# First attention of a four-stage stack: each head of a pair in its own 64 partitions, and a new order of its matmuls

## The diff under test

In the first attention alone, head 0 of a unit takes partitions 0 to 63 of the query and key tiles and head 1 takes 64 to 127: 32 of data, one for the maxima, 31 of zeros. Matmuls by rows and by keys contract over the 64 partitions of their head. Since the row pass now contracts over the maxima's partition as well, that one is set to zero by a small DMA with each load; a unit is loaded by seven DMAs, not three. The order on TensorE becomes row, keys, row, values, twice per step, with heads alternating between neighbours. In both attentions the order of the row items alternates between the heads, the key tiles' constant is set one head at a time, and TensorE waits for that ahead of its first row.

```diff
-WIDE = [m for m in ROWS if m[3] == CH]
-SLIM = [m for m in ROWS if m[3] < CH]
+WIDE = [m for two in zip(*[[m for m in ROWS if m[3] == CH and m[0] == a] for a in range(2)]) for m in two]
+SLIM = [m for two in zip(*[[m for m in ROWS if m[3] < CH and m[0] == a] for a in (1, 0)]) for m in two]
 ROWS = [m for two in zip(WIDE, SLIM) for m in two]
...
-    KR = 3 * HD
-    LOADS = 7 if exact else 3
+    KR = 3 * HD if exact else HD
+    KEPT = KR if exact else 2 * HD
+    LOADS = 7
+    WIDTH = 2 if exact else 1
...
-        qs = [a_.sb(f"qs{u}", [P, 2, SEQ], DT) for u in range(SLOTS)]
-        ks = [a_.sb(f"ks{u}", [P, 2, SEQ], DT) for u in range(SLOTS)]
+        qs = [a_.sb(f"qs{u}", [P, WIDTH, SEQ], DT) for u in range(SLOTS)]
+        ks = [a_.sb(f"ks{u}", [P, WIDTH, SEQ], DT) for u in range(SLOTS)]
...
+        def head(a, rows):
+            return (slice(0, rows), a) if exact else (slice(2 * HD * a, 2 * HD * a + rows), 0)
+
+        def row_of(a):
+            return (slice(KR, KR + 1), a) if exact else (slice(2 * HD * a + KR, 2 * HD * a + KR + 1), 0)
...
+                    else:
+                        for a in range(2):
+                            for dst, first in ((qs[u], 0), (ks[u], D)):
+                                sp.dma_start(dst[2 * HD * a:2 * HD * a + HD, 0, :],
+                                             QK[0, bass.ds(first + row0 + a * HD, HD), bass.ds(b0, SEQ)]
+                                             ).then_inc(s_ld[u], 16)
+                            rows, at = row_of(a)
+                            sp.dma_start(qs[u][rows, at, :], ks[u][KR + 1:KR + 2, 0, :]).then_inc(s_ld[u], 16)
...
-                    pool.wait_ge(s_init, 1 + u)
-                    nc.gpsimd.memset(ks[u][KR:KR + 1, :, :], MS).then_inc(s_init, 1)
+                    for a in range(2):
+                        rows, at = row_of(a)
+                        if not exact:
+                            pool.wait_ge(s_zero[u], 4)
+                        pool.wait_ge(s_init, 1 + 2 * u + a)
+                        nc.gpsimd.memset(ks[u][rows, at, :], MS).then_inc(s_init, 1)
...
-                    last = nc.tensor.matmul(pS[:, slot, 0:w], qs[u][0:KR, a, i * P:(i + 1) * P],
-                                            ks[u][0:KR, a, half * CH:half * CH + w],
+                    rows, at = head(a, KEPT)
+                    last = nc.tensor.matmul(pS[:, slot, 0:w], qs[u][rows, at, i * P:(i + 1) * P],
+                                            ks[u][rows, at, half * CH:half * CH + w],
                                             start=True, stop=not diag)
...
-                    for a in range(2):
-                        last = nc.tensor.matmul(pA[:, n % 2, a, 0:w], ks[u][0:KR + 1, a, j * P:(j + 1) * P],
-                                                qs[u][0:KR + 1, a, q0:q0 + w], start=True, stop=True)
+                    for a in (lead, 1 - lead):
+                        rows, at = head(a, KR + 1 if exact else KEPT)
+                        last = nc.tensor.matmul(pA[:, n % 2, a, 0:w], ks[u][rows, at, j * P:(j + 1) * P],
+                                                qs[u][rows, at, q0:q0 + w], start=True, stop=True)
...
+                        for i in range(2):
+                            lead = 1 - ROWS[rows_at(n)[2 * i][1]][0]
+                            if turn and i == 0:
+                                next_keys(r, u, n + 2, more, lead)
+                                turn_maxima(*unit(r, u, 1))
+                            for by, idx in items[2 * i:2 * i + 1]:
+                                row_item(*unit(r, u, by), idx)
+                            if not (turn and i == 0):
+                                next_keys(r, u, n + 2 + i, more, lead)
+                            for by, idx in items[2 * i + 1:2 * i + 2]:
+                                row_item(*unit(r, u, by), idx)
+                            times_v(r, u, n + i)
+
+                pe.wait_ge(s_init, 1 + 2 * SLOTS)
                 for idx in range(NROW):
                     row_item(0, 0, idx)
...
                         for buf in (qs[u], ks[u]):
-                            nc.vector.memset(buf[:, :, :], 0.0).then_inc(s_zero[u], 1)
+                            for a in range(2):
+                                nc.vector.memset(buf[2 * HD * a + HD:2 * HD * (a + 1), 0, :], 0.0).then_inc(s_zero[u], 1)
```

More of the change, by code:

```diff
@@ L560, in load @@
                     row0, b0 = (g % PER_BATCH) * (2 * HD), (g // PER_BATCH) * SEQ
[L561 to L565, removed]
+                    if exact:
+                        for p, row, kp in [(0, 0, 0), (0, HD, 1), (1, 2 * HD, 0)]:
+                            for dst, part, first in ((qs[u], p, 0), (ks[u], kp, D)):
+                                sp.dma_start(dst[row:row + HD, :, :],
+                                             QK[part, bass.ds(first + row0, 2 * HD), bass.ds(b0, SEQ)]
+                                             .rearrange("(a d) n -> d a n", a=2)).then_inc(s_ld[u], 16)
+                    else:
[6 more added lines that the diff above has]
+                            sp.dma_start(qs[u][rows, at, :], ks[u][KR + 1:KR + 2, 0, :]).then_inc(s_ld[u], 16)
                     sp.dma_start(vt[u][:, :, :],
@@ L573, in put_maxima @@
                     for a in range(2):
-                        sp.dma_start(qs[u][KR:KR + 1, a, :],
+                        rows, at = row_of(a)
+                        sp.dma_start(qs[u][rows, at, :],
                                      mT[QT * a:QT * (a + 1), u % 2, :]).then_inc(s_row[u], 16)
@@ L618, in _ @@
                     for u in range(SLOTS):
-                        sp.wait_ge(s_zero[u], 2)
+                        sp.wait_ge(s_zero[u], 4)
                 for u in range(3):
@@ L638, in _ @@
                 for u in range(SLOTS):
-                    if not exact:
-                        pool.wait_ge(s_zero[u], 2)
-                    pool.wait_ge(s_init, 1 + u)
-                    nc.gpsimd.memset(ks[u][KR:KR + 1, :, :], MS).then_inc(s_init, 1)
+                    for a in range(2):
+                        rows, at = row_of(a)
+                        if not exact:
+                            pool.wait_ge(s_zero[u], 4)
+                        pool.wait_ge(s_init, 1 + 2 * u + a)
+                        nc.gpsimd.memset(ks[u][rows, at, :], MS).then_inc(s_init, 1)
                 pool.sem_inc(s_rs, 16)
@@ L688, in turn_maxima, with keys @@
                     nc.tensor.transpose(pS[0:2 * QT, (u * USES + NROW) % 2, 0:P], mm_[:, :], identf[:, :]).then_inc(s_s, 1)
-                def keys(r, u, n):
+                def keys(r, u, n, lead=0):
                     c, j, q0, w, first, final = KEYS[n]
@@ L714, in times_v, with next_keys @@
                     last.then_inc(s_pv, 1)
+                def next_keys(r, u, n, more, lead):
+                    if n < NKEY:
+                        keys(r, u, n, lead)
+                    elif more >= 1:
+                        keys(*unit(r, u, 1), n - NKEY, lead)
                 def step(r, u, more):
@@ L719, in step @@
                         items = [i for i in rows_at(n) if i[0] <= more]
-                        if n == NKEY // 2 and more >= 1:
-                            turn_maxima(*unit(r, u, 1))
-                        for i in range(2):
-                            for by, idx in items[i:i + 1]:
-                                row_item(*unit(r, u, by), idx)
[L725 to L732, removed]
+                        turn = n == NKEY // 2 and more >= 1
+                        if exact:
+                            if turn:
+                                turn_maxima(*unit(r, u, 1))
+                            for i in range(2):
+                                for by, idx in items[i:i + 1]:
+                                    row_item(*unit(r, u, by), idx)
+                                next_keys(r, u, n + 2 + i, more, 0)
+                            for by, idx in items[2:]:
+                                row_item(*unit(r, u, by), idx)
+                            times_v(r, u, n)
+                            times_v(r, u, n + 1)
+                            continue
+                        for i in range(2):
+                            lead = 1 - ROWS[rows_at(n)[2 * i][1]][0]
+                            if turn and i == 0:
+                                next_keys(r, u, n + 2, more, lead)
+                                turn_maxima(*unit(r, u, 1))
+                            for by, idx in items[2 * i:2 * i + 1]:
+                                row_item(*unit(r, u, by), idx)
+                            if not (turn and i == 0):
+                                next_keys(r, u, n + 2 + i, more, lead)
+                            for by, idx in items[2 * i + 1:2 * i + 2]:
+                                row_item(*unit(r, u, by), idx)
+                            times_v(r, u, n + i)
+                pe.wait_ge(s_init, 1 + 2 * SLOTS)
                 for idx in range(NROW):
```

(1 more changed line is left out.)

## The computation

```python
# x: (4, 1024, 512), 16 heads of 32; L0 attention in bfloat16, L1 attention in float32
def _L0_attn_ref(x, W_qkv, b_qkv, W_out, b_out):
    q, k, v = jnp.split(x @ W_qkv + b_qkv, 3, axis=-1)          # each to (batch, head, token, 32)
    coef = jnp.einsum('bhqd,bhkd->bhqk', q_h, k_h) / scale
    coef = jnp.where(causal[None, None], coef, -inf)
    attn = jax.nn.softmax(coef, axis=-1)
    return jnp.einsum('bhqk,bhkd->bhqd', attn, v_h) ... @ W_out + b_out

x = x + _layernorm(_L0_attn_ref(_layernorm(x), ...))
x = x + _layernorm(_L0_ffn_ref(_layernorm(x), ...))
x = x + _layernorm(_L1_attn_ref(_layernorm(x), ...))
x = x + _layernorm(_L1_ffn_ref(_layernorm(x), ...))
```

## The kernel as it stood

| | |
|---|---|
| median of three runs | 3333.86 us |
| lowest to highest | 3328.64 to 3334.98 us |
| the profiled execution's own time | 3335.92 us |
| its span | 3334.2 us |
| mean granted TensorE clock | 0.935 |
| TensorE, VectorE, ScalarE, GpSimd busy over the span | 85%, 61%, 43%, 28% |
| first attention | about 185 to 712 us of the span |
| second attention | about 1692 to 2340 us of the span |

### Its profile

The page is one execution under the profiler, slowest core; times in us unless marked ns, Lnnn a source line. Parts: engine busy times, 40 slices in busy tenths (PEclk is TensorE's granted clock), DMA queues, the critical chain, the costliest instruction groups (busy, mean ns, idle before and its releaser), DMA issues. The chain is left out here.

```text
span 3334.2 us, 52360 instructions
## 1 busy us (share of the span) xinstructions
PE 2832.8 (85%) x16808; PEld 1304.5 (39%) x16808; DVE 2030.4 (61%) x4130; ACT 1445.3 (43%) x2105; POOL 931.2 (28%) x1108
## 2 busy tenths in 40 slices
PE   5768888859999999299979999999565999898898
PEld 2323333324444444144423333333233446665343
DVE  5668888844554443233346666665585676765885
ACT  3436666642222232134325555555366115664232
POOL 2422212212233333134321111111375002231762
PEclk8879999989999999699979999999787999999899
DMA  4221211221111200322233222321686216987642
GB/s 144 87 56 42 46 45 42 50 73 26 38 51 48 54 14 13 154 77 90 101 95 75 65 65 70 75 65 43 189 285 229 89 35 234 308 292 254 210 133 101
DMA packets 236778, 347.21 MB, mean 104 GB/s; under 512 B 97511, under 2 KB 131943, under 8 KB 228048
## 3 DMA queue, kind: packets, MB, share of 16 engines
q1 hardware_dynamic: 220256, 307.60, 30.0%
q0 software_dynamic: 15360, 30.26, 3.1%
q10 hardware_dynamic: 1008, 7.34, 0.6%
HBM read 242.78 MB, written 122.16 MB: 109 GB/s over the span
## 5 line engine op out<-in xcount | busy, mean ns | idle before, releaser
L792 DVE TENSOR_REDUCE b_mx<-b_pS 128x1 f32<-128x512 f32 (+3 forms) x1536 | 788.4, 553 | 269.0 <-PE b_pS L675 203.7
L757 ACT ACTIVATE b_pt<-b_pA 128x1024 bf16<-128x1024 f32 (+7 forms) x768 | 580.1, 808 | 522.7 <-PE b_pA L697 516.2
L675 PE MATMUL b_pS<-b_ks,b_qs 96*128 96x512 bf16 (+7 forms) x1536 | 487.7, 340 | 110.4 <-DVE b_mx L792 64.8
L654 POOL TENSOR_SCALAR_AFFINE_SELECT b_pt<-b_pt 128x256 bf16<-128x256 bf16 (+1 forms) x512 | 201.9, 406 | 960.3 <-ACT b_pt L757 960.1
L711 PE MATMUL b_pO<-b_pt,b_vt 128*33 128x512 f32 (+7 forms) x2304 | 382.8, 439 | 0.2
L697 PE MATMUL b_pA<-b_qs,b_ks 97*128 97x512 f16 (+7 forms) x1536 | 370.8, 327 | 3.6 <-ACT b_pt L757 3.5
L2204 PE MATMUL m_pG<-m_xT,we 128*128 128x512 f16 x1536 | 344.1, 381 | 7.2 <-DMA m_xT<-xnt 7.2
L1289 PE MATMUL d_pG<-d_xT,Wg 128*128 128x512 bf16 x1408 | 314.7, 382 | 20.4 <-DVE d_xT L1451 19.7
L675 PEld LDWEIGHTS b_pS<-b_ks,b_qs 96*128 96x128 bf16 (+1 forms) x1536 | 148.2, 97 | 457.3 <-DVE b_mx L792 339.6
L1301 PE MATMUL d_pY<-Wd,d_hT 128*128 128x512 f16 x1056 | 232.8, 379 | 5.0 <-POOL d_hT L1382 5.0
L679 PE MATMUL b_pS<-identb,mask_qk 128*128 128x128 bf16 x1024 | 229.7, 225 | 0.0
(11 more groups left out here) (283 smaller groups left out, 3894.8 us busy)
## 6 DMA issues: line engine op xcount, KB each, us to landing
qk<-a_qk SPq DMA_DIRECT2D x24, 1024.0 KB, 4.1
b_qs<-qk SPq DMA_DIRECT2D x128, 128.0 KB, 2.8
b_ks<-qk SPq DMA_DIRECT2D x128, 128.0 KB, 3.0
ot<-b_ot SPq DMA_DIRECT2D x128, 128.0 KB
m_ws<-in_L_ffn_Wg SPq DMA_DIRECT2D x64, 256.0 KB, 4.4
m_ws<-in_L_ffn_Wu SPq DMA_DIRECT2D x64, 256.0 KB, 4.6
m_ws<-in_L_ffn_Wd SPq DMA_DIRECT2D x64, 256.0 KB, 5.5
yb<-m_ye SPq DMA_DIRECT2D x64, 256.0 KB, 4.3
```

The costliest lines, as they stand in the source:

```text
L654: nc.gpsimd.affine_select(out=diag, in_=diag, compare_op=ALU.is_ge, fill=0.0, base=0, pattern=[[0, 2], [1, P]], channel_multiplier=-1).the ...
L675: last = nc.tensor.matmul(pS[:, slot, 0:w], qs[u][0:KR, a, i * P:(i + 1) * P], ks[u][0:KR, a, half * CH:half * CH + w], start=True, stop=n ...
L757: nc.scalar.activation(pt[:, n % RINGP, :, 0:w], pA[:, n % 2, :, 0:w], ACT.Exp, scale=scale).then_inc(s_exp, 1)
L792: nc.vector.tensor_reduce(mx[:, half, a, i:i + 1], pS[:, (u * USES + idx) % 2, 0:w], AX.X, ALU.max).then_inc(s_mx, 1)
```

## Timing with the edit

Change in run time: +5.3%.

The changed kernel takes 3505.8 us, median of four runs (3503.1 to 3509.0), against 3331.25 us for the kernel before on the same chip: a ratio of 1.0531, 95% interval 1.0519 to 1.0544, about 175 us slower. My range ended at 3380 us.

What follows compares the result with a forecast made beforehand. The prediction took VectorE's maxima and its waits for two refilled pS buffers as the bound, not TensorE. Sum: 3333.9 - 3 (rows queueing less) + 4 (starts) + 0 (second attention), about 3335 us, range 3314 to 3380.

Steps and rivals of the forecast that it cites:

- What bounds the stage: First attention's steady state: VectorE, 83% busy, waits for two pS buffers to be refilled, 2.0 us a unit; TensorE not short.
- TensorE's 87% falls, perhaps to 65%: First attention: overlapping row and key matmuls lower TensorE's busy share, mostly off the path; 0.1 us a unit, -3 us.
- The loss that I named: First attention: TensorE, less busy, drops to the 0.5 clock level; some 2 us a unit, near 3400 us; slower overall 0.35.
- The row order: First attention: same wide rows behind slim ones in the new order, so VectorE's 2.0 us wait a unit stays.
- the starts: Starts of both attentions: sixteen smaller clears, four more DMA issues and the wait for constants add about 4 us.
- second attention, which I put at 0: Second attention: it keeps its order of engines, so its time changes by 0.

## Afterwards

### Why the prediction was wrong

**What decided the outcome.** In the first attention TensorE's granted clock stays at 0.50, 1.2 GHz, where it was 1.00, because the row and keys matmuls now contract over 64 rows of the array. A unit of two heads takes 21.07 us, not 15.52, and over the whole first attention that is 170 us, where the kernel's time grew by 175 us. The cause is shown from both sides. With the new order but 96 and 97 rows the clock was 1.00 and a unit took 15.52 us. With 64 rows and both heads in the same partitions, so that no two matmuls can overlap, it was 0.50 and a unit took 26.3 us. And with the changed kernel, its loads and layout as they are, given one useless matmul more per item of values, 512 columns long, the clock returned to 1.00 and the time fell from 3506 to 3420 us when that matmul used 128 rows, but the clock stayed at 0.50 and the time rose to 3606 us when it used 64. The waits of the mask's weight load, which loads 128 rows behind 64-row matmuls, do not decide it: at 0.50 they took 36% of the time in that 64-row run, where the clock stayed, and as much in a run with a matmul of 128 rows and 256 columns, where it later rose. What exactly the clock follows, beyond that the rows at work count, stays open.

**What bounds the stage: right for the kernel before, void after.** I read that VectorE's row maxima, and the time until a freed score buffer is filled again, set the pace, with TensorE having room. At full clock that held: the new order alone left the unit at 15.52 us. After the change VectorE is busy 63 of 100 us, and TensorE, 99.7% busy, sets the pace.

**"TensorE's 87% falls, perhaps to 65%": the step that failed.** I expected the overlap of row and keys matmuls to lower TensorE's busy share, off the path. The share rose to 99.7%. The overlap is there: with both heads in the same 64 rows, at the same clock, a unit takes 5.2 us more. But I took the clock for given while I changed what it hangs on, and my sum has no term for the changes between 64-row and 128-row matmuls. The fixed columns of a unit are 25,088, with the two heads' values counted once (two values matmuls of 512 columns take 0.61 us together at 1.2 GHz). At one column a cycle they need 10.5 us at 2.4 GHz and 20.9 us at 1.2 GHz, an estimate that fits the trace of the run without overlap: a pair of 512-column keys matmuls took 1.06 us there and a single one 0.63. That run's unit of 26.3 us is 5.4 us longer than its columns need; weight loads wait in it, the mask's most (70.3 of 250 us), but no run says how much each of them costs. Full overlap of rows and keys would leave 13.2 us at 1.2 GHz by the same reckoning. So the lower clock sets the scale of 21.07 us, and what the overlap gives back, 5.2 us, is about what goes to time without columns.

**The loss that I named was the right one, at a third of its size.** I named a fall of the clock as the strongest loss, gave it some 2 us a unit and 3400 us, taken from a stretch at the stage's start with a clock of 0.56 (215 to 230 us), and then let my range end at 3380 us, below it. The 2 us do not follow from the shares that I set beside them: VectorE's work of a unit, 83% of 15.52 us, at 67.5% busy takes 19.1 us, 3.6 us more, which is some 114 us or about 3449 us. And for most of that stretch, up to 225.7 us, only rows run, no keys and no values, so it showed VectorE's longer waits and not TensorE's missing capacity. Measured: 5.55 us a unit. The price of a slower clock has to be worked out from the whole work of the steady state: the columns were all in the kernel before.

**The same stretch also held a warning that I did not weigh enough.** From 215 to 225 us TensorE was 63% busy with score matmuls over 96 rows and masks over 128, at a clock of 0.50, and the clock did not rise until keys and values joined. How busy TensorE is by the records does not tell: with both heads in the same 64 rows it was busy 100.00 of 100 us at 0.50. The Trainium skill, TensorE: Matmul & The Clock Gate, section What's actually happening, has the throttle set by how busy TensorE has been recently. The added matmuls, over 128 rows and over 64, agree if busy means how much of the array works; taken as the busy share of the profile, the rule is contradicted by this case.

**The row order and the starts.** I expected the new order of the row items to change nothing in the first attention's steady state, and it did not. In the second attention, which I put at 0, 31 units take 4 us more (606.4 to 610.2 us); with the row order of before and the new layout they took 607.5 us, so most of it is the row order. I gave the starts 4 us; the first attention's first maxima are copied 2.9 us later.

**A second cost lies behind the clock.** With the useless matmul of 128 rows and 512 columns added, at a clock of 1.00, a unit takes 17.1 us, and with one of 256 columns 16.5 us. Drawn on to none that gives about 15.8 us, an estimate and not a run: no better than the 15.52 us of before. From 450 to 650 us in the run with 512 columns, waits as total us, times, longest:

```profile
PEld b_pS L701 <- issue: 37.2, 150, 0.4
PEld b_pS L697 <- DVE b_mx L843: 36.2, 162, 0.3
```

Even at full clock the mask's weight load stands idle for 0.25 us each time, behind a pair of 64-row matmuls. That is some 3 us a unit of idle weight load; how much of what the overlap saves at full clock it takes away, no run shows. The drain on a change of tiling mode that the Trainium skill names in TensorEngine Tiling (Array Packing), Key Properties, agrees with it. Whether the changed kernel without any added matmul would keep 1.00 once it had it, was not tried.

### What to carry to other kernels

Before matmuls are packed into parts of the array, ask what the clock will make of it: here going from 96 contraction rows to 64 cost more than the overlap gave, although 64 of the 96 held only zeros. A profile that shows TensorE 100% busy says nothing about the clock, so read the granted clock beside the busy share. Work out what the stage would cost at 1.2 GHz from all its columns; if that is far over the present pace, a fall of the clock is a main case and not a tail. And packing can pay only where TensorE is what is short: in the kernel before it was VectorE that set the pace, so the overlap had little to win.

### What the runs showed of the hardware

- The lower level goes together with a TensorE that the profile shows busy without a gap: 100.00 us of 100 at a granted clock of 0.50, with 64-row matmuls between masks and values of 128 rows. The same added matmul of 512 columns lifted the clock when it ran over 128 rows and not when it ran over 64.
- Rows that hold only zeros count. With 96 contraction rows, 64 of them zeros, the clock was 1.00; the same data in 64 rows, in the same order, had 0.50.
- One loop can stand at either level. With an added matmul of 128 rows and 256 columns the clock was 0.50 for over 300 us, then 1.00 for the rest, with no change in the program; four runs ranged from 3374 to 3484 us.
- Matmuls of 64 rows in different halves of the array start within 0.01 us of each other, and a 512-column row matmul takes 0.60 us at 0.50 in such a pair as well as without one.
- The weight load of a 128-row matmul behind 64-row ones is no longer hidden: 0.25 us of idle time each at a clock of 1.00, 0.49 us each at 0.50.
